# Eight-core pre-norm attention and expert layer: first weight casts, one load and the layout of the scratch stores are moved

## What was changed

It has these parts. In PLAN, ScalarE's cast of wk's first quarter (W K 0) goes behind its normalisation of tile 0, and the cast of wq's first quarter (W Q 0) goes from between T_high 0 and T_high 1 to behind T_high 3; GpSimd's low part of it follows. SyncE issues x's last pair in front of wq's first quarter. The columns of wq and wk are reordered on the host so that a partition is dimension*8 + head; the pair swap, the rotary tables and the head mask follow; the three stores of each rotated part are written with the 16 dimensions outermost instead of the 8 heads. The DRAM layout and the loads of the stacks stay. The last low parts of the attention output count on a semaphore of their own, last_low.

```diff
 PLAN = """
-    stats 0; stats 1; rstd 0; W K 0; norm_even 0; W_low K 0; rstd 1; T 0; norm_odd 0; T 1; T_high 0; W Q 0; T_high 1; norm_even 1;
-    stats 2; norm_odd 1; T_low 0; T_low 1; T 2; rstd 2; stats 3; norm_even 2; T_high 2; W_low Q 0; rstd 3; T_low 2; T 3; T_high 3;
+    stats 0; stats 1; rstd 0; norm_even 0; W K 0; W_low K 0; rstd 1; T 0; norm_odd 0; T 1; T_high 0; T_high 1; norm_even 1;
+    stats 2; norm_odd 1; T_low 0; T_low 1; T 2; rstd 2; stats 3; norm_even 2; T_high 2; rstd 3; T_low 2; T 3; T_high 3; W Q 0;
+    T_low 3; W_low Q 0; norm_odd 2; T 4; T_high 4; W V 0; norm_even 3; W V 1; K 0 0 0; T 5; K 0 0 1; T 6; K 0 0 2; norm_odd 3;
...
             load_x(2)
+            load_x(3)
             load_w("Q0", wq, first)
-            load_x(3)
             load_w("V", wv, slice(0, D))
...
-                    sp.dma_start(dst[:, slot], high_of(kind, d, c).bitcast(F32)).then_inc(done, 16)
+                    sp.dma_start(dst[:, slot].rearrange("h d t -> d h t"), high_of(kind, d, c).bitcast(F32)).then_inc(done, 16)
                 sp.wait_ge(low_ready, r + 1)
-                sp.dma_start(dst[:, 1 if kind == "K" else 2], low[:, r % 2, 0:n].bitcast(F32)).then_inc(low_stored[r % 2], 16)
+                sp.dma_start(dst[:, 1 if kind == "K" else 2].rearrange("h d t -> d h t"), low[:, r % 2, 0:n].bitcast(F32)).then_inc(
+                    low_stored[r % 2], 16)
...
-            swap = [lane ^ 1 for lane in range(32)]
+            swap = [lane ^ HPT for lane in range(32)]
...
-                nc.vector.tensor_tensor(at_hl[:, 1, d, cols], att[:, d, cols], at_hl[:, 0, d, cols].bitcast(F32), ALU.subtract).then_inc(att_low, 1)
+                nc.vector.tensor_tensor(at_hl[:, 1, d, cols], att[:, d, cols], at_hl[:, 0, d, cols].bitcast(F32), ALU.subtract).then_inc(last_low, 1)
...
-                        pe.wait_ge((att_high, att_low)[a], turn)
+                        if a == 1 and d == KT - 1:
+                            pe.wait_ge(last_low, turn - d)
+                        else:
+                            pe.wait_ge((att_high, att_low)[a], turn)
...
-    pair = (np.arange(P) % HD) // 2
-    sign = np.where(np.arange(P) % 2 == 0, -1.0, 1.0).astype(np.float32)
+    pair = np.arange(P) // HPT // 2
+    sign = np.where(np.arange(P) // HPT % 2 == 0, -1.0, 1.0).astype(np.float32)
...
-    consts[np.arange(P), C_HEAD + np.arange(P) // HD] = 1.0
+    consts[np.arange(P), C_HEAD + np.arange(P) % HPT] = 1.0
...
+    def within_head_first(w):
+
+        return np.ascontiguousarray(np.asarray(w).reshape(D, KT, HPT, HD).transpose(0, 1, 3, 2).reshape(D, D))
+
     shared = {
-        "wq": np.ascontiguousarray(L0_attn_wq), "wk": np.ascontiguousarray(L0_attn_wk),
+        "wq": within_head_first(L0_attn_wq), "wk": within_head_first(L0_attn_wk),
```

More of the change, by code:

```diff
@@ L113 @@
 PLAN = """
-    stats 0; stats 1; rstd 0; W K 0; norm_even 0; W_low K 0; rstd 1; T 0; norm_odd 0; T 1; T_high 0; W Q 0; T_high 1; norm_even 1;
-    stats 2; norm_odd 1; T_low 0; T_low 1; T 2; rstd 2; stats 3; norm_even 2; T_high 2; W_low Q 0; rstd 3; T_low 2; T 3; T_high 3;
-    T_low 3; norm_odd 2; T 4; T_high 4; W V 0; norm_even 3; W V 1; K 0 0 0; T 5; K 0 0 1; T 6; K 0 0 2; norm_odd 3; T_low 4;
-    W_low V 0; T_high 5; T_high 6; W V 2; W V 3; W_low V 1; K 0 0 3; T_low 5; W_low V 2; T 7; V 0 0; read K 0 0; T_high 7; V 0 1;
@@ L118 @@
[L118 to L129, removed]
@@ L130 @@
-    M 1 5 0; V 4 3; V 5 0; M 1 5 1; M 1 6 0; W_low Q 2; W_low K 3; reduce 1 4 0; reduce 1 4 1; reduce 1 5 0; reduce 1 5 1;
+    stats 0; stats 1; rstd 0; norm_even 0; W K 0; W_low K 0; rstd 1; T 0; norm_odd 0; T 1; T_high 0; T_high 1; norm_even 1;
+    stats 2; norm_odd 1; T_low 0; T_low 1; T 2; rstd 2; stats 3; norm_even 2; T_high 2; rstd 3; T_low 2; T 3; T_high 3; W Q 0;
+    T_low 3; W_low Q 0; norm_odd 2; T 4; T_high 4; W V 0; norm_even 3; W V 1; K 0 0 0; T 5; K 0 0 1; T 6; K 0 0 2; norm_odd 3;
@@ new lines @@
+    T_low 4; W_low V 0; T_high 5; T_high 6; W V 2; W V 3; W_low V 1; K 0 0 3; T_low 5; W_low V 2; T 7; V 0 0; read K 0 0;
+    T_high 7; V 0 1; W K 1; T_low 6; swap K 0 0; T_low 7; V 0 2; W_low V 3; Q 0 0 0; V 0 3; copy_V 0; cosine K 0 0; sine K 0 0;
+    ones 0; W_low K 1; Q 0 0 1; Q 0 0 2; Q 0 0 3; K 0 1 0; K 0 1 1; read Q 0 0; add K 0 0; high K 0 0; low K 0 0; swap Q 0 0;
+    cosine Q 0 0; sine Q 0 0; K 0 1 2; K 0 1 3; V 1 0; V 1 1; add Q 0 0; read K 0 1; high Q 0 0; W Q 1; masks; low Q 0 0; K 1 0 0;
@@ new lines @@
+    V 1 2; V 1 3; K 1 0 1; swap K 0 1; diagonal 0 0; cosine K 0 1; sine K 0 1; K 1 0 2; W_low Q 1; copy_V 1; diagonal 0 1;
+    add K 0 1; diagonal 0 2; diagonal 0 3; high K 0 1; low K 0 1; K 1 0 3; K 1 1 0; M 0 0 0; M 0 1 0; K 1 1 1; K 1 1 2; M 0 2 0;
+    read K 1 0; swap K 1 0; sine K 1 0; reduce 0 0 0; reduce 0 1 0; reduce 0 2 0; cosine K 1 0; M 0 3 0; reduce 0 3 0; add K 1 0;
+    K 1 1 3; M 0 4 0; M 0 4 1; Q 1 0 0; Q 1 0 1; Q 1 0 2; V 2 0; V 2 1; read K 1 1; swap K 1 1; high K 1 0; diagonal 1 0;
@@ new lines @@
+    sine K 1 1; reduce 0 4 0; M 0 5 0; M 0 5 1; Q 1 0 3; cosine K 1 1; diagonal 1 1; reduce 0 4 1; reduce 0 5 0; low K 1 0;
+    load 0; reduce 0 5 1; add K 1 1; V 2 2; M 0 6 0; read Q 1 0; swap Q 1 0; reduce 0 6 0; M 0 6 1; V 2 3; reduce 0 6 1; V 3 0;
+    M 0 7 0; M 0 7 1; V 3 1; V 3 2; cosine Q 1 0; sine Q 1 0; diagonal 1 2; diagonal 1 3; add Q 1 0; reduce 0 7 0; copy_V 2;
+    W K 2; W Q 2; V 3 3; M 1 0 0; copy_V 3; high K 1 1; high Q 1 0; W K 3; W Q 3; M 1 1 0; reduce 0 7 1; rows 0; M 1 2 0; M 1 3 0;
@@ L131 @@
+    V 4 0; M 1 4 0; reduce 1 0 0; W_low K 2; reduce 1 1 0; round 0; reduce 1 2 0; diagonal 2 0; reduce 1 3 0; V 4 1; M 1 4 1;
+    V 4 2; M 1 5 0; V 4 3; V 5 0; M 1 5 1; M 1 6 0; W_low Q 2; W_low K 3; reduce 1 4 0; reduce 1 4 1; reduce 1 5 0; reduce 1 5 1;
     reduce 1 6 0; V 5 1; M 1 6 1; V 5 2; M 1 7 0; reduce 1 6 1; reduce 1 7 0; M 1 7 1; S 0 0; V 5 3; S 0 1; S 0 2; copy_V 4;
@@ L346, in preln_block @@
         scores_ready, exp_done, pv_done, out_copied = sem("scores_ready"), sem("exp_done"), sem("pv_done"), sem("out_copied")
-        inverted, att_high, att_low = sem("inverted"), sem("att_high"), sem("att_low")
+        inverted, att_high, att_low, last_low = (sem(n) for n in ("inverted", "att_high", "att_low", "last_low"))
         end_loaded = [sem(f"end_loaded{w}") for w in range(4)]
```

## What the kernel has to compute

```python
x = x + attention(layernorm(x))              # x: 2 x 1024 x 512; 32 heads of 16, rotary, causal
x = x + ffn(layernorm(x))                    # 8 LoRA experts of rank 16, top 2

q, k, v = x @ wq, x @ wk, x @ wv             # wq, wk, wv, wo: 512 x 512
# rotary turns each pair of neighbouring dimensions (2i, 2i+1) of a head of q and k
o0 = x0 * cos - x1 * sin
o1 = x0 * sin + x1 * cos
probs = softmax(causal(q @ k.T / sqrt(16)))
return (probs @ v) @ wo

combine = top-2 weights of softmax(xf @ W_router.T)
out = xf @ W_base.T + b_base + 2.0 * sum_e combine[e] * (xf @ A[e].T) @ B[e].T
```

## Where the time went without the edit

| | |
|---|---|
| time, median of 3 runs | 191.38 us (189.6 to 192.12) |
| the profiled execution: time / span | 189.98 us / 188.2 us (8 cores: 186.1 to 188.2) |
| TensorE busy | 167.4 us (89%) |
| VectorE / ScalarE / GpSimd busy | 124.8 / 95.5 / 73.8 us |
| TensorE busy, span 0 to 9 / 9 to 18 / 18 to 24 us | 5.20 / 3.68 / 5.98 us, granted clock 1.00 / 0.66 / 0.65 |
| TensorE busy, span 24 to 50 / 50 to 100 / 100 to 146 us | 25.86 / 47.64 / 44.34 us, granted clock 1.00 |
| TensorE busy, span 146 to 167 / 167 to 188 us | 20.19 / 14.49 us |
| chain that ended last | PE 74%, DMA 9%, VectorE 8%, ScalarE 3%, issue 3% |

### One profiled run, no edit

The page is one execution under the profiler, slowest core; times in us unless marked ns, Lnnn a source line. Parts: engine busy times, 40 slices in busy tenths (PEclk is TensorE's granted clock), DMA queues, the critical chain, the costliest instruction groups (busy, mean ns, idle before and its releaser), DMA issues.

```text
span 188.2 us, 3538 instructions; the slowest of 8 cores (186.1 to 188.2 us)
## 1 busy us (share of the span) xinstructions
PE 167.4 (89%) x1311; PEld 121.9 (65%) x1311; DVE 124.8 (66%) x252; ACT 95.5 (51%) x208; POOL 73.8 (39%) x78
## 2 busy tenths in 40 slices
PE   6435999999999899999979979999899899997692
PEld 2125888867666677767857657767576566875471
DVE  6389487788886553177969967988468440067853
ACT  2065764624543752283447574787893566541110
POOL 8558586466775020004644200078270073002430
PEclk9975699999999999999999999999999999999999
DMA  4999931544846553172343849996549600000002
GB/s 135 213 299 355 318 131 35 190 147 143 240 144 176 186 151 65 13 212 69 87 144 123 240 120 229 362 180 176 202 105 228 143 3 0 0 3 0 0 0 111
DMA packets 15744, 26.72 MB, mean 142 GB/s; under 512 B 1648, under 2 KB 7408, under 8 KB 15728
## 3 DMA queue, kind: packets, MB, share of 16 engines
q1 hardware_dynamic: 15728, 26.51, 49.9%
HBM read 18.11 MB, written 8.39 MB: 141 GB/s over the span
## 4 chain that ended last, share of the span: by engine, by line
PE 74%; DMA 9%; DVE 8%; ACT 3%; issue 3%; SPq 1%; DVEq 0%; ACTq 0%
PE ps L948 28%; PE ps L1026 11%; PE ps L1000 11%; PE ps L1059 9%; DMA v_all<-x 5%; DMA query_stack<-q_parts 4%; PE ps L1086 3%; PE ps L1074 3%; PE ps L1034 2%; PE ps L1003 2%; PE ps L957 1%; ACT q_diag L652 1%; DVE small L745 1%; DVE xT L760 1%; PE ps L1104 1%
## 5 line engine op out<-in xcount | busy, mean ns | idle before, releaser
L672 ACT ACTIVATE probs<-ps 128x384 f32<-128x384 f32 (+3 forms) x88 | 42.9, 522 | 33.1 <-PE ps L1034 23.5
L802 DVE TENSOR_REDUCE max_parts<-ps 128x1 f32<-128x512 f32 x64 | 36.1, 584 | 17.5 <-PE ps L1000 8.9
L1000 PE MATMUL ps<-k_high,q_diag 128*128 128x512 f32 (+2 forms) x96 | 35.2, 401 | 3.4 <-issue 2.7
L948 PE MATMUL ps<-xT,w_hl 128*128 128x512 f32 (+1 forms) x144 | 35.0, 378 | 0.8 <-ACT v_all L661 0.8
L1026 PE MATMUL ps<-query_stack,key_stack 128*128 128x512 f32 (+7 forms) x128 | 34.8, 351 | 0.8 <-DMA query_stack<-q_parts 0.8
L948 PEld LDWEIGHTS ps<-xT,w_hl 128*128 128x128 f32 x144 | 24.2, 196 | 4.1 <-issue 0.9
L948 PE MATMUL ps<-w_hl,xT 128*128 128x512 f32 x96 | 26.2, 402 | 0.0
L1000 PEld LDWEIGHTS ps<-k_high,q_diag 128*128 128x128 f32 x96 | 18.3, 193 | 10.0 <-issue 4.6
L1026 PEld LDWEIGHTS ps<-query_stack,key_stack 128*128 128x128 f32 x128 | 22.5, 195 | 2.9 <-DMA query_stack<-q_parts 0.9
L550 POOL TENSOR_TENSOR rot<-rot,tables 128x512 f32<-128x512 f32 (+1 forms) x9 | 11.6, 1293 | 32.1 <-DVE swapped L769 32.0
L1059 PE MATMUL ps<-probs,v_all 128*32 128x96 f32 (+7 forms) x512 | 20.7, 291 | 0.0
(11 more groups left out here) (100 smaller groups left out, 237.0 us busy)
## 6 DMA issues: line engine op xcount, KB each, us to landing
key_stack<-k_parts SPq DMA_DIRECT2D x8, 768.0 KB, 5.4
k_parts<-k_high SPq DMA_DIRECT2D x16, 256.0 KB
v_all<-x SPq DMA_DIRECT2D x4, 512.0 KB, 8.4
k_parts<-low SPq DMA_DIRECT2D x8, 256.0 KB
query_stack<-q_parts SPq DMA_DIRECT2D x16, 96.0 KB, 6.0
probs<-wv SPq DMA_DIRECT2D x1, 1024.0 KB, 12.5
q_parts<-q_high SPq DMA_DIRECT2D x8, 128.0 KB
raw_end<-wo SPq DMA_DIRECT2D x1, 1024.0 KB, 8.8
```

The source lines that it names most:

```text
L672: nc.scalar.activation(probs_of[b % 2][:, probs_at(u):probs_at(u) + cols], score_bank(g, u)[:, 0:cols], ACT.Exp, scale=SCALE).then_inc(exp ...
L802: nc.vector.tensor_reduce(max_parts[:, i - NB // 2, a:a + 1], src, AX.X, ALU.max).then_inc(max_read, 1)
L948: done = mm(out_ap, stationary(a), moving(b), start=first and p == 0, stop=last_of_group and p == 2)
L1000: last = mm(bank, q_diag[:, g % 2, i].rearrange("p h q -> p (h q)"), k_high[:, g // 2 % 2, a * CHUNK:a * CHUNK + n], start=True, stop=not ...
```

## Timing with the edit

Run time went down by 0.66%.

The kernel after took 189.63 us in the median of 20 runs (189.0 to 190.74), the kernel before 191.67 us in 20 runs timed with it (189.6 to 194.82). The ratio is 0.9934, 95% interval 0.9909 to 0.996: about 1.3 us less (0.0066 * 191.67), within 2% and clear of noise. The profiled execution took 189.12 us, its slowest core's span was 187.3 us, against 189.98 and 188.2 us before.

A forecast was written before the change was run, and what follows sets the result against it. TensorE was taken to bound the kernel from 24 us, so only its start and waits reaching it could give time. 0.3 us (start) + 0.8 us (stack wait) = 1.1 us off 191.38 gives 190.3 us, range 188.3 to 192.0.

The forecast's parts named there:

- the stores, through one wait of TensorE: TensorE's single wait for a stack: stores landing some 2.5 us sooner remove it, 0.8 us.
- nearly all of the faster stores stays hidden: SyncE's waits for low parts, 10.5 us in two: only TensorE's 0.8 us can be gained, the rest was hidden already.
- How the stores help: Stores with 16 outermost rows spread over more DMA engines and land some 2.5 us sooner.
- The start: Before 24 us: little more than VectorE's 0.37 us of idling ahead of 12.32 us can be had, counted as 0.3 us.
- wq's low part: GpSimd at the start: it delays wv's low parts and V; start loses 1.5 us, time 192.9 us; no separate chance.
- take bandwidth from the weights' loads: DMA at the start: faster stores slow the weights' loads; loses 1.5 us, time 192.9 us; no separate chance.
- an earlier return of the granted clock: 18 to 24 us, clock 0.65: transposing at 9 us might restore it sooner, at most 2 us; no separate chance.
- TensorE bounds the kernel from 24 us on: From 24 us: TensorE is busy 25.86 of 26, 47.64 of 50 and 44.34 of 46 us; only waits reaching it count.

## Afterwards

### Why the prediction was right, and where a step of it missed

**The main cause: the stores, through one wait of TensorE.** The kernel took 189.63 instead of 191.67 us in the median, by the ratio 1.3 us less. The prediction took 0.8 of its 1.1 us from the stores. SyncE issues all transfers in order, and the load of the key and query stack of head group 6 stands behind the last stores of rotated keys. With the 16 dimensions outermost in the stores, that load started at 136.2 instead of 138.0 us in the median of the cores, and the waits of up to 0.8 us that three cores had for the stack were gone. Four measurements bear it out. With the stores alone the kernel took 189.48 us against 191.21, ratio 0.9921 (0.9893 to 0.9949), as much as the whole change with 0.9934 (0.9909 to 0.996). With the old stores, and only eight unrelated loads (of x_own, the core's own rows of x for the residual) taken from in front of them in SyncE's queue, it took 189.72 us, ratio 0.9936 (0.9905 to 0.9967). With the whole change and these loads moved it took 189.73 us, ratio 0.993 (0.9894 to 0.9966), so the second remedy adds nothing, and neither do the start, the swap, mask and tables, or the semaphore of the change. With eight more issues in front of the old stores all cores waited 2.8 to 5.2 us for the stack, and the ratio was 1.0311.

**That nearly all of the faster stores stays hidden** was right. TensorE's busy time from 24 to 146 us is the same within 0.01 us in each stretch. SyncE still waits for the landing of low parts of keys, 9.5 us in two waits on one core where it was 10.5, and none of it reaches TensorE any more.

**How the stores help was off.** The prediction had them land some 2.5 us sooner, a figure that no measurement stood behind. What got shorter is the time for which the stores hold SyncE: the six last ones kept it for 6.4 us before and 4.2 us after, in the median of the cores. From the end of the last issue to the stack's load it was 5.6 us in both. A shorter landing showed only with the unrelated loads out of the way: there it was 5.2 us in the median with the new stores and 6.3 with the old, and the stack's load started at 134.2 and at 135.5 us.

**The size of this term was probably too low.** The stores alone gave 1.5 us (0.0079 * 191.21; the interval is 1.0 to 2.0) and not 0.8. The other three kernels whose stack comes early gave 1.2 to 1.3 us, and their intervals reach down to 0.6 to 0.8 us. The 0.8 us was the wait of the slowest core in one profiled execution of 189.98 us, which is 1.4 us under the median of 191.38 that the sum started from. The spans of all cores in the other executions show where the rest lies: in single slow cores. Of the 22 executions of the kernel before that enter the ratio of the stores alone, 12 had a core that took 189.0 us or more; of the 23 with the stores alone or with the unrelated loads moved, and of the 20 of the whole change, none had; with both the change and the loads moved, 1 of 11 had. The slowest core came down from 189.1 to between 187.7 and 188.0 us in the median, and the median core only from 187.5 to between 186.9 and 187.1. How such a core's time divides between a longer wait and a lower granted clock stays open, as none of those executions was traced. In the trace of the kernel with the start alone, the two slowest cores (189.0 and 188.7 us) had waited 0.6 and 0.9 us and also ran from 167 to 175 us at a granted clock of 0.88 and 0.86, where the slowest core of the traced kernel before had 1.00; other cores show such a stretch without a wait.

**The start was to give 0.3 us, and gave nothing that can be seen.** With the start alone the kernel took 191.61 us against 191.21, ratio 1.0015 (0.9973 to 1.0057); 0.3 us would be 0.9984, which that interval doesn't exclude, but the traces show no such gain. Tile 0 was normalised 2.5 us earlier, at 7.76 us, and ScalarE was never what the chain ran through: VectorE was, with statistics, normalisation and low parts back to back from the landing of x's third pair on. TensorE's transposition of tile 4, the first of the third pair, started at 17.2 us in the median of the cores before and 17.3 after, and the long run of projections behind it at 24.2 us in both. On the core where VectorE came 0.6 us earlier, the granted clock from 18 to 24 us was 0.58 instead of 0.65, and the projections began at 24.78 us where it had been 24.67. The step that failed is counting as a gain the 0.37 us for which VectorE idled on one core.

**The rivals.** One was that wq's low part, now in front of wv's on GpSimd, would push V back. It did no harm: it ran at 18.37 us, and wv's, which had started at 20.32 us, now started at 19.92. Nor did the stores take bandwidth from the weights' loads so that it showed: TensorE was busy 25.85 us from 24 to 50 us, where it had been 25.86. On the faster side stood an earlier return of the granted clock, thanks to a first transposition at 8.72 instead of 11.19 us. It didn't come: between that transposition and the next TensorE still waited 2.5 us for VectorE's tile, and from 18 to 24 us the clock was some 0.7 in the median of the cores before and no higher after, 0.67.

**One reading was too wide.** The prediction said that TensorE bounds the kernel from 24 us on. That holds to 167 us; from there to 188 us TensorE was busy only 14.49 of 21 us before and 13.45 after. No term hung on it.

The time of 189.63 us lay in the range of 188.3 to 192.0 us, 0.7 us from the 190.3 that was forecast. That the sum of 1.1 us came so near the measured 1.3 is in part luck: 0.3 too much for the start and some 0.4 to 0.7 too little for the stores partly cancelled.

### What to carry to other kernels

Where one engine issues all transfers in order, look at what stands in its queue ahead of the one transfer that the busy engine waits for, and how long it holds the queue: here, moving loads that nobody needed yet was worth as much as spreading the stores over twice the engines. Such a gain is used up once the wait is gone, so two remedies for it aren't added. And where a program ends with the slowest of eight cores, a wait of 0.8 us in one profile isn't its price: removing this one took 1.2 to 1.5 us off the time, as the slowest core of each execution gained more than the median core. The spans of all cores over many executions show that, and one trace doesn't.

### What the runs showed of the hardware that I had not expected

- The issue of a store itself got shorter with the new outermost dimension, though the bytes are the same: the last two stores of high parts, which followed three other stores without a gap, kept SyncE 2.82 us before and 1.37 us after; the two ahead of them took 1.24 and 1.16 us. With the eight loads moved away and gaps between the issues, the last two took 1.28 us with the old layout too. So the time isn't the layout's alone; it depends on what was issued just before.
- A wait of 5.2 us near the end cost more than itself: the granted clock fell to 0.50 and was back at 1.00 some 4.5 us after the products had begun again. On that core this is an estimated 2.1 us on top of the wait; the time rose by 6.0 us.
